# A bank and a row of its own for a block's first stretch of tiles, merged with the faded sums in SBUF

### What is the reference?

```python
for l in range(L):                                   # 3 layers
    Q = typed(x, W_Q[l], node_type); K = ...; V = ...
    kt = typed(K[src], W_E[l], edge_type)
    scores = sum(Q[dst] * kt, -1) / sqrt(HD) * mu[l].T[edge_type]
    m = segment_max(scores, dst)
    e = exp(scores - m[dst])
    s = segment_sum(e, dst)
    agg = segment_sum(V[src] * (e / (s[dst] + 1e-10))[..., None], dst)
    ...                                              # Wo, norm, feed-forward, norm
```

### Which lines change?

The multiplication in PSUM is gone, and with it the waits of TensorE and ScalarE for it. The tiles of a block are now cut into stretches: a block that begins inside a window that was open before starts a stretch of its own there. A stretch has its own bank (cleared as each bank is), and the block's first stretch is copied to one of two rows beside the windows (FIRST_ROW, FIRST_ROW + 1). Ten pair steps after the block's weights are made, at the first step of a later block (MERGE), VectorE multiplies the row of the window, as the blocks before left it, by the factor into `faded_sums` (`fade_sums`), and after the step's scores it adds the block's first row to it and writes the window's row (`add_first`). A block that begins with a new window reads a row of zeros instead. The words that name banks and rows are computed in the preparation (once per execution), where VectorE gets some twenty more passes over rows of 896 and as many short ones over rows of 56 marks (one per block).

```diff
+FIRST_ROW, ZERO_ROW, UNREAD_ROW = ROWS, ROWS + 2, ROWS + 3
 SUM_BANK, SUM_BANKS = 5, 3
+MARKS = CHUNKS * P // TILES
...
-ROW_TOP = (ROWS - 1) * UROW
+ROW_TOP = UNREAD_ROW * UROW
...
+                def banks(of):
+
+                    then(v.tensor_scalar(row_int, of, 43.0, None, ALU.mult))
+                    then(v.tensor_single_scalar(row_int, row_int, 7, ALU.arith_shift_right))
+                    then(v.scalar_tensor_tensor(out=bank_row[:, OWN], in0=row_int, scalar=-float(SUM_BANKS), in1=of,
+                                                op0=ALU.mult, op1=ALU.add))
+                    then(v.tensor_scalar(row_tmp[:], bank_row[:, OWN], float(SUM_BANKS - 1), None, ALU.is_lt))
+                    then(v.scalar_tensor_tensor(out=bank_row[:, NEXT], in0=bank_row[:, OWN], scalar=1.0, in1=row_tmp[:],
+                                                op0=ALU.add, op1=ALU.mult))
+                    then(v.tensor_scalar(row_tmp[:], bank_row[:, OWN], 0.0, None, ALU.is_equal))
+                    then(v.scalar_tensor_tensor(out=bank_row[:, LAST], in0=row_tmp[:], scalar=float(SUM_BANKS),
+                                                in1=bank_row[:, OWN], op0=ALU.mult, op1=ALU.add))
+                    then(v.tensor_scalar(bank_row[:, LAST], bank_row[:, LAST], -1.0, None, ALU.add))
...
+                then(v.tensor_tensor_scan(marks[:, MORE_THAN], marks[:, GOES_ON], g.zeros[:, 0:MARKS], 0.0, ALU.add, ALU.add))
...
+                v.tensor_tensor(blocks_of(stretch), by_block, spread(MORE_THAN), ALU.add)
+                then(v.tensor_tensor(blocks_of(past), by_block, spread(START_W), ALU.subtract))
+                v.scalar_tensor_tensor(out=blocks_of(where[:, 0]), in0=blocks_of(past), scalar=0.0, in1=spread(TO_FIRST),
+                                       op0=ALU.is_equal, op1=ALU.mult)
+                then(v.scalar_tensor_tensor(out=blocks_of(where[:, 1]), in0=blocks_of(past), scalar=1.0, in1=spread(TO_NEXT),
+                                            op0=ALU.is_equal, op1=ALU.mult))
+                then(v.tensor_tensor(where[:, 0], where[:, 0], where[:, 1], ALU.add))
+                then(v.tensor_tensor(where[:, 0], where[:, 0], wrow[:], ALU.add))
+
+                then(v.tensor_tensor(past[:, 1:lists], stretch[:, 1:lists], stretch[:, 0:lists - 1], ALU.not_equal))
+                then(v.scalar_tensor_tensor(out=where[:, 0], in0=where[:, 0], scalar=-float(UNREAD_ROW), in1=past,
+                                            op0=ALU.add, op1=ALU.mult))
+
+
+                then(v.tensor_scalar(marks[:, START_W], marks[:, START_W], 1.0, None, ALU.add))
+                then(v.scalar_tensor_tensor(out=marks[:, END_W], in0=marks[:, START_W], scalar=-float(ZERO_ROW),
+                                            in1=marks[:, GOES_ON], op0=ALU.add, op1=ALU.mult))
+                pairs = g.tab[0:1, 0:2 * BLOCKS].rearrange("p (b c) -> p b c", c=2)
+                v.tensor_scalar(pairs[:, :, 0], marks[0:1, START_W, 0:BLOCKS], float(UROW), None, ALU.mult)
+                v.tensor_scalar(pairs[:, :, 1], marks[0:1, END_W, 0:BLOCKS], float(ZERO_ROW), float(UROW), ALU.add, ALU.mult)
...
+                banks(wrow[:])
...
+                banks(stretch)
                 table(g.tab, LOTS, WORDS, 32, 0, 2 * LAG_Q, wrow, UROW, 2 * UROW)
                 table(g.tab, LOTS, WORDS, 32, LOT, 2 * LAG_SUM, own, 512, first_bank)
                 table(g.tab, LOTS, WORDS, 32, 2 * LOT, 2 * LAG_SUM, following, 512, first_bank)
                 table(g.tab, LOTS, WORDS, 64, 0, LAG_EVAC, previous, 512, first_bank)
-                table(g.tab, LOTS, WORDS, 64, LOT, LAG_EVAC, wrow, UROW, 0)
-                v.tensor_scalar(g.tab[0:1, 1:BLOCKS], own[0:1, TILES - 1:NT - 1:TILES], 512.0, float(first_bank), ALU.mult, ALU.add)
-                table(g.gcn_tab, GCN_LOTS, GCN_WORDS, 32, 0, 0, own, 512, first_bank)
-                table(g.gcn_tab, GCN_LOTS, GCN_WORDS, 32, LOT, 0, following, 512, first_bank)
-                table(g.gcn_tab, GCN_LOTS, GCN_WORDS, 64, 0, GCN_EVAC, previous, 512, first_bank)
-                table(g.gcn_tab, GCN_LOTS, GCN_WORDS, 64, LOT, GCN_EVAC, wrow, UROW, 0)
+                table(g.tab, LOTS, WORDS, 64, LOT, LAG_EVAC, where[:, 0], UROW, UNREAD_ROW * UROW)
...
+MERGE = 0
...
+        faded_sums = sb("at_faded_sums", [P, UROW])
...
-                        need(act, rescaled, first_of_block)
+                        need(act, merged, first_of_block - 1)
...
-                        need(act, rescaled, b - 2)
+                        need(act, merged, b - 1)
...
-                        if slot % DUOS == 0:
-                            need(t, rescaled, 2 * turn + slot // DUOS)
...
+                def fade_sums(b, par):
+
+                    to, before = load_words(nc, g.tab[0:1], DVE_ENGINE, 2 * b, [ROW_TOP, ROW_TOP])
+                    to, before = g.sums[:, bass.ds(to, UROW)], g.sums[:, bass.ds(before, UROW)]
+                    v.lower_ap(to)
+                    v.lower_ap(before)
+                    v.wait_ge(faded, b + 1)
+                    need(v, merged, b)
+                    v.wait_ge(evacuated, TILES * (b + 1) + 1)
+                    v.tensor_tensor(faded_sums[:].rearrange("p (h e) -> p h e", h=HEADS),
+                                    before.rearrange("p (h e) -> p h e", h=HEADS),
+                                    fade[:, par, :, None].to_broadcast([P, HEADS, UHEAD]), ALU.mult).then_inc(merging, 1)
+                    return to
+
+                def add_first(b, par, to):
+
+                    first = (FIRST_ROW + par) * UROW
+                    v.wait_ge(merging, b + 1)
+                    v.tensor_tensor(to, faded_sums[:], g.sums[:, first:first + UROW], ALU.add).then_inc(merged, 1)
...
+                    merge = soft_block(i, k, MERGE, 3)
+                    if merge:
+                        b, par = merge
+                        to = fade_sums(b, par)
...
-                    if blk := soft_block(i, k, SOFT_RESCALE):
-                        b, par = blk
-                        if not (isinstance(b, int) and b == 0):
-                            word, = load_words(nc, g.tab[0:1], DVE_ENGINE, b, [SUM_TOP])
-                            state = flat[:, bass.ds(word, UROW)].rearrange("p (h e) -> p h e", h=HEADS)
-                            v.lower_ap(state)
-                            v.wait_ge(faded, b + 1)
-                            v.wait_ge(summed, TILES * b)
-                            v.tensor_tensor(state, state, fade[:, par, :, None].to_broadcast([P, HEADS, UHEAD]),
-                                            ALU.mult).then_inc(rescaled, 1)
+                    if merge:
+                        b, par = merge
+                        add_first(b, par, to)
...
+                add_first(BLOCKS - 1, (BLOCKS - 1) % 2, fade_sums(BLOCKS - 1, (BLOCKS - 1) % 2))
...
-        g.sums = sb("sums", [P, ROWS * UROW])
+        g.sums = sb("sums", [P, (ROWS + 4) * UROW])
```

More of the change, by code:

```diff
@@ L211, in index_tiles @@
         sems = []
+        lists = CHUNKS * P
         CHUNK = 5
@@ L257, in index_tiles @@
         bank_row = sb("ix_bank_row", [P, 3, CHUNKS * P])
-        row_int = sb("ix_row_int", [P, CHUNKS * P], I32)
-        row_tmp = sb("ix_row_tmp", [P, CHUNKS * P])
+        row_int = low_bits[:].rearrange("p c e -> p (c e)")
+        stretch, past = (listed[:].rearrange("p c e -> p (c e)")[:, k * lists:(k + 1) * lists] for k in range(2))
+        free = dist[:].rearrange("p b u e -> p (b u e)")
+        where = free[:, 0:2 * lists].rearrange("p (k t) -> p k t", k=2)
+        marks = free[:, 2 * lists:2 * lists + 9 * MARKS].rearrange("p (m b) -> p m b", m=9)
+        row_tmp = deg_cols
         cleared, iotas, loaded, loaded_rest, packed, tabled, rowed = (
@@ L280, in index_tiles @@
         x_rows = g.sums[:, 0:WINDOWS * D].rearrange("p (w c) -> p w c", c=D)
-        lists = CHUNKS * P
         whole = N // P
@@ L560, in _ @@
                 v.tensor_scalar(g.before[:, 1:BLOCKS], wrow[:, TILES - 1:NT - 1:TILES], -float(P), 1.0, ALU.mult, ALU.add)
-                then(v.tensor_scalar(row_int[:], wrow[:], 43.0, None, ALU.mult))
-                then(v.tensor_single_scalar(row_int[:], row_int[:], 7, ALU.arith_shift_right))
                 OWN, NEXT, LAST = range(3)
-                then(v.scalar_tensor_tensor(out=bank_row[:, OWN], in0=row_int[:], scalar=-float(SUM_BANKS), in1=wrow[:],
-                                            op0=ALU.mult, op1=ALU.add))
@@ L566, in _ @@
[L566 to L571, removed]
@@ L572, in _ @@
-                then(v.tensor_scalar(bank_row[:, LAST], bank_row[:, LAST], -1.0, None, ALU.add))
+                def banks(of):
[10 more added lines that the diff above has]
+                    then(v.tensor_scalar(bank_row[:, LAST], bank_row[:, LAST], -1.0, None, ALU.add))
@@ L584, in table @@
                                         whole_row[:, 0:count, LOT - turn:LOT], float(factor), float(offset), ALU.mult, ALU.add)
```

(51 more changed lines are left out.)

### What does the profiler show before the change?

One profiled execution on the slowest core, in us unless ns is written; L12 is line 12 of the kernel. 1 busy time (PEld: TensorE's weight loads), 2 busy tenths in 40 slices (PEclk: granted clock), 3 DMA queues, 4 the chain that ended last, 5 costly groups with the idle time before them and its releaser, 6 DMA issues. The chain is left out here.

```text
span 8376.8 us, 134347 instructions
## 1 busy us (share of the span) xinstructions
PE 5985.7 (71%) x28156; PEld 4545.6 (54%) x28157; DVE 4660.8 (56%) x12269; ACT 3400.3 (41%) x10912; POOL 4246.6 (51%) x4007
## 2 busy tenths in 40 slices
PE   1566665686777777898677777789877777777990
PEld 1343443484555555788555555568775555555880
DVE  6233333645655655674466556567545556556767
ACT  6233333234544545323345444442234444445222
POOL 0666666245655655234555555533355555554334
PEclk6788878788988988999888888899989889888995
DMA  2433343576665666105766666631286666665102
GB/s 98 120 116 118 116 119 117 117 245 194 180 175 169 179 177 173 32 30 161 223 173 179 174 172 172 177 78 31 65 267 179 171 171 176 177 171 132 30 28 96
DMA packets 599955, 1188.78 MB, mean 142 GB/s; under 512 B 89303, under 2 KB 359087, under 8 KB 599711
## 3 DMA queue, kind: packets, MB, share of 16 engines
q0 software_dynamic: 239984, 774.78, 33.9%
q1 hardware_dynamic: 311491, 372.73, 13.3%
q10 hardware_dynamic: 48364, 39.97, 1.7%
HBM read 980.36 MB, written 213.21 MB: 142 GB/s over the span
## 5 line engine op out<-in xcount | busy, mean ns | idle before, releaser
L1427 POOL DMA_INDIRECT at_kv<-kv_table,at_stage x2496 | 2590.9, 1038 | 1853.0 <-issue 695.2
L1526 PE MATMUL ps<-at_wv,at_hot 128*128 128x264 f32 x4992 | 1699.4, 435 | 583.0 <-DVE ps L1636 337.1
L1443 ACT COPY sums<-ps x2499 | 948.8, 380 | 2034.0 <-PE ps L1526 868.5
L1539 PE MATMUL ps<-sums,at_hot_t 128*128 x4992 | 1528.5, 436 | 34.3 <-issue 18.7
L1584 DVE TENSOR_TENSOR at_prod<-ps,at_kv 128x512 f32<-128x512 f32 x1248 | 856.1, 686 | 1133.3 <-remote 743.5
L1526 PEld LDWEIGHTS ps<-at_wv,at_hot 128*128 128x128 f32 x4992 | 894.3, 213 | 963.9 <-issue 432.5
L1507 PE MATMUL ps<-zeros_b 128*128 128x264 bf16 x2505 | 755.0, 302 | 579.5 <-ACT sums L1443 358.9
L1539 PEld LDWEIGHTS ps<-sums,at_hot_t 128*128 128x128 f32 x4992 | 992.7, 220 | 316.2 <-issue 67.7
L702 POOL DMA_INDIRECT gc_rows<-x_scaled,gc_stage x832 | 806.8, 970 | 476.7 <-remote 221.3
L1625 DVE TENSOR_REDUCE at_score<-at_prod 128x16 f32<-128x512 f32 x1248 | 845.8, 678 | 0.9
L1602 DVE TENSOR_TENSOR at_wv<-at_kv,at_weight 128x462 f32<-128x462 f32 x1248 | 785.6, 630 | 33.7 <-ACT at_weight L1480 15.2
(11 more groups left out here) (293 smaller groups left out, 7840.7 us busy)
## 6 DMA issues: line engine op xcount, KB each, us to landing
kv_table<-pj_v SPq DMA_DIRECT2D x150, 396.0 KB, 3.3
kv_table<-pj_k SPq DMA_DIRECT2D x150, 384.0 KB, 2.6
at_hot_t<-hot_columns SPq DMA_DIRECT2D x156, 256.0 KB
at_kv<-kv_table,at_stage POOLq DMA_INDIRECT x2496
at_hot<-hot_rows SPq DMA_DIRECT2D x156, 256.0 KB
at_rec<-block_records SPq DMA_DIRECT2D x156, 226.0 KB
pj_x<-x_state ACTq DMA_DIRECT2D x150, 128.0 KB, 2.2
an_x<-x_state SPq DMA_DIRECT2D x75, 256.0 KB, 2.7
```

What stands on the lines that cost most here:

```text
L1427: nc.gpsimd.indirect_dma_start(kv[:, 2 * k + j, :], None, g.tab_d.rearrange("t n c -> (t n) c"), bass.IndirectOffsetOnAxis(index, 0)).then ...
L1443: act.copy(dest, source).then_inc(evacuated, 1)
L1526: t.matmul(own[j], hot[:, slot % HRING, j, :], wv[:, slot % WRING, j, :], start=False, stop=True, skip_group_check=True).then_inc(summed, 1)
L1539: mm = t.matmul(ps[:, slot % QRING, j * D:(j + 1) * D], hot_t[:, slot % HRING, j, :], q_rows[j], start=True, stop=True)
```

### What were the times without the change?

| | before |
| --- | --- |
| median of 3 runs | 8393.17 us |
| the profiled execution's own time | 8378.66 us |
| its span in the profile | 8376.8 us |
| mean granted TensorE clock | 0.868 |
| PE busy | 5985.7 us (71%) |
| DVE busy | 4660.8 us (56%) |
| POOL busy | 4246.6 us (51%) |
| ACT busy | 3400.3 us (41%) |
| 900 us inside one layer's edges (2200 to 3100 us) | PE 660.87, DVE 537.46, POOL 529.33, ACT 448.70 us busy |
| gathers of keys and values in these 900 us | 504, so a block of 16 every 28.6 us |

### Did it help?

Run time went up by 0.75%.

The kernel after takes 8454.0 us (median of 9 runs, 8443.8 to 8461.86); the kernel before took 8387.75 us in the same comparison (10 runs). The ratio is 1.0075, 95% interval 1.0065 to 1.0085: 63 to 66 us slower, where 8245 us was forecast.

What follows compares the result with a forecast made beforehand. No engine is full in the edge part; a loop of waits bounds each block. From 8393 us, less 205 for the rescaling wait, plus 35 for the merge and 20 for the preparation: about 8245 us, range 8080 to 8400.

Steps and rivals of the forecast that it cites:

- The step that failed: Attention blocks: 60% of TensorE's 2.2 us rescaling wait, 205 of at most 342 us, lies on the loop and is saved.
- the forecast's share of it: TensorE's rescaling wait: 60% taken as on the loop, the rest caught up by queues with slack elsewhere.
- The preparation was forecast at 20 us: Preparation: some twenty more passes of 896 at up to 1.09 us, 20 us, all exposed.
- The merge was forecast at 35 us: VectorE, each block: one more 128x264 pass of about 0.43 us, 67 us in all, half exposed.
- The way to slower that was named: VectorE's step: merge waits for ScalarE's copy, delaying scores; about 8570 us; slower by over 0.3% had chance 0.13.
- its first half: Way to slower, TensorE: its 2.2 us wait a block was slack all along.
- its price of 156 us: Way to slower, head of VectorE's step: merge waits for ScalarE's copy, 1 us a block, 156 us more.

### Why was the prediction wrong?

**What moved the time.** The measured 0.75% is the sum of three parts, taken from runs beside the kernel before. Taking the rescaling and its waits away, with nothing in its place, gave 0.21% back (ratio 0.9979, interval 0.9966 to 0.9993), 17 us. The whole change without its merge (ratio 1.0011) stood 0.32% above that, 20 us by the medians and 27 us by the ratios; the preparation of the new tables takes 21 to 29 us of the traces, so it is about all of it. The merge added the rest, 0.64%, 54 us. The main cause of the outcome is the first part: TensorE's wait for the rescaling, 2.2 us a block and 337 us in all, was nearly free, so that nothing paid for the other two.

**The step that failed.** The forecast took 60% of that wait, 205 us, as time on the loop that closes a block (weighing, gather, landing, the block's last scores, softmax chain, weighing again). Its reason was that whatever holds up the weighing delays the fetches, and these the next scores. With the rescaling left out and all else as before, it gave 17 us. It did not free the fetches: GpSimd's wait for buffers (for VectorE's weighing + for ScalarE's) was 671.9 + 422.2 = 1094 us before, 877.3 + 202.4 = 1080 us without the rescaling, and 928.6 + 235.2 = 1164 us in the kernel after. And time won after the rescaling is lost again before the next softmax chain: without the rescaling VectorE's idle time ahead of the products fell from 1133 to 606 us, and that ahead of the softmax chain grew from 674 to 1061 us.

The forecast also had no term for the clock. The median of the granted clock over the runs was 0.878 in the kernel before, 0.862 without the rescaling and 0.863 in the change without its merge, each beside it. So the kernels with more waiting ahead of the softmax chain (1061 and 1080 us against 674) ran at a lower clock. How much of the time won went there is not shown.

**That the gathers hide it.** With one gather for each pair of tiles instead of two the kernel before took 7382.72 us, 966 us less than with all gathers, and the kernel after 6951.82 us. The same change, with its preparation and merge, then gained 430.9 us, 2.76 us a block. This is more than TensorE's 336.8 us of waiting there; ScalarE waited 416.7 us for the same rescaling, and in the stretch of 2200 to 2800 us the granted clock went from 0.97 to 1.00. So the same wait is dear once the gathers are halved, and the forecast's share of it would have been too small there. In the full kernel the gathers of keys and values are part of what closes the block. The runs do not show by which way: GpSimd's issuing, the transfers, or the late signals of TensorE that went with them.

**What the long wait is.** VectorE's idle time ahead of the softmax chain in the kernel after, 1108.3 us, ends for 772.3 us (84 waits) on a signal for which the profile names no sender ("remote"). One such wait in the timeline of the kernel after:

```profile
4402.18 0.27 PE L1617 MATMUL ps<-ident,at_score 128*128 128x128 f32 x1
...
4406.36 0.38 ACT L1515 COPY sums<-ps  x1 [4.67 <-remote]
...
4407.07 0.94 POOL L1499 DMA_INDIRECT at_kv<-kv_table,at_stage  x1 [0.30 <-issue]
...
4409.22 0.38 ACT L1515 COPY sums<-ps  x1 [2.18 <-remote]
...
4410.12 0.16 DVE L1705 TENSOR_TENSOR at_ends<-tile_hot,at_ends_max 128x1 f32<-128x1 f32 x1 [9.18 <-remote]
```

VectorE's `at_ends` needs TensorE's transposition, the first line, which by the profile ends at 4402.45, and starts 7.7 us after it. It waits for two more signals, the block's record that a DMA brings and TensorE's step of the block before; by the trace these were there by 4360.67 and 4384.12 us, while the semaphore that the transposition alone raises moved at 4409.93 us. So the late one is TensorE's. The Trainium skill (Perfetto Trace Analysis, Summary: the profiler window per engine type) says that the end shown for TensorE is estimated, and that the travel of its signals is hidden from the profile. This trace agrees so far as the 7.7 us lie behind the end that is shown; it doesn't tell whether the matmul or its signal was late. In the stretch of this wait TensorE's clock fell to its lower level, 1.2 GHz (3 us each: TensorE's busy time first, granted clock third from the end):

```profile
4402.00:4405.00 3.00, 1.13 (x5) 0.40 (x3) 0.00 (x0) 0.00 (x0) 2.32 (x3) 1.00 0.77 232
4405.00:4408.00 3.00, 0.73 (x3) 0.32 (x3) 0.00 (x0) 0.68 (x2) 2.39 (x3) 0.95 0.82 207
4408.00:4411.00 3.00, 1.34 (x4) 1.07 (x5) 0.88 (x4) 1.78 (x7) 0.01 (x1) 0.50 0.52 157
```

Such late signals were in the kernel before too, mostly at another step: 743.5 us ahead of VectorE's products, 38.2 us ahead of the softmax chain, 663.6 us ahead of ScalarE's copies. With half the gathers ScalarE's copies and the softmax chain have no such wait, in the kernel before or after, and the products 21.9 and 17.3 us. So late signals of TensorE go with the full number of gathers, which two pairs of kernels show; how the gathers bring them about is not shown, nor how much of the time runs through them.

**The smaller terms.** The preparation was forecast at 20 us and cost 21 to 29, so this term was sound. The merge was forecast at 35 us, as one more pass half exposed, and cost 54. The price rests on ratios of 1.0075 with the merge and 1.0011 and 1.0006 without it. As a mechanism that estimate fell too: moved into VectorE's longest idle stretch the merge kept its price (ratio 1.0066 beside 1.0075, with intervals that overlap), and with 8 columns instead of 264 the kernel was slower still (1.0143, interval 1.0123 to 1.0163). The Trainium skill (GPSIMD Engine Reference, Specifications) says that GpSimd shares its SBUF interfaces with VectorE and contends with instructions of two SBUF inputs. Both passes of the merge are such; the run with 8 columns, whose passes take 0.16 us instead of 0.43, gives no support for that as the price here. What makes up the price of the merge stays open.

**The way to slower that was named.** The forecast's way to slower had TensorE's 2.2 us as slack all along, which is nearly what happened, and the merge at the head of VectorE's step waiting for ScalarE's copy at 1 us a block. That wait was small (37.0 us in all, 60 times, in a second profile of the kernel after). So its first half was right and its price of 156 us was not.

### What carries over to other kernels?

A wait that two engines show for each block is a price only if the loop that closes the block runs through it. Here 337 us of it were worth 17. Before such a wait is removed, lighten the leg that is suspected of closing the loop (here half the gathers) and see whether the wait becomes dear: here it did, and removing it gained 431 us. Then the order of work is clear, first that leg, then the wait.

And an idle stretch of an engine is no proof that work is free there: moved into VectorE's longest idle stretch, the merge kept its price of 0.6 to 0.7%. Why it did is not shown.

### What did the runs show of the hardware that was not expected?

- TensorE's signals can reach the other engines several us after the end that the profile draws: 7.5 us at the place above. Waits of this kind ("remote") made 780.6 us ahead of ScalarE's copies and 772.3 us ahead of the softmax chain in the kernel after, and none at either place with half the gathers.
- The granted clock was lower with all gathers than with half of them: 0.85 in the kernel after (2200 to 3100 us), 1.00 in the same kernel with half the gathers (2200 to 2800 us), with TensorE busy 73% of the stretch in the one and 91% in the other.
- Less work on VectorE did not make the kernel faster: with passes of 0.16 us instead of 0.43 the merge stood at a ratio of 1.0143, the full one at 1.0075, each against the kernel before beside it. The cause is not known.
